# A decoder layer on one core: the feed-forward's first loads and norm moved into the last attention slots, and the last job's exponentials alternated between two pairs of PSUM banks

## The diff under test

Four things. The two first input groups of the feed-forward are loaded by SP ahead of its slot 63, into a buffer that now lies over the attention's input buffers (`srcs`), and their statistics, moments and scale factors are computed within slot 63: DVE's whole prologue stands there between the score maxima 1 and 2, POOL's two small operations after its first one. ScalarE's prologue (norm and high half of group 0) stands in slot 64 after the last exponential, ahead of the split of job 63's first half of the outputs. POOL's prologue (low half, then the residual sum) and SP's (turn, next load) stand after slot 64 and ahead of slot 65. And in slot 64, where no scores are computed, the shifted scores of odd p go to `score_bank` and not to `exp_bank`, so that TensorE waits for the exponential before the last one, not for the last. The weights of the feed-forward are loaded by SP after its slot 63.

```diff
@@ -43,9 +43,10 @@
 
 SQ, SK, SV, SO, XQ, XK, XV, XO = range(8)
 STACK_DMAS = 3 * FT // 2 + 1
-PREPARED = 33775
+PREPARED = 33839
 PREPARED_LATE = 528
 LEAD = 6
+SPARE = 2
 CTX_RINGS = 3
 
 
@@ -133,10 +134,13 @@
             att.slots(lambda s: att.sync(sp, s), 1, 2)
             prep.store_made(sp)
             att.load_context(sp)
-            att.slots(lambda s: att.sync(sp, s), 2, LAST)
+            att.slots(lambda s: att.sync(sp, s), 2, LAST - 1)
             mlp.load_first(sp)
+            att.slots(lambda s: att.sync(sp, s), LAST - 1, LAST)
+            mlp.load_made(sp)
+            att.slots(lambda s: att.sync(sp, s), LAST, LAST + 1)
             mlp.sync(sp, -1)
-            att.slots(lambda s: att.sync(sp, s), LAST, LAST + 2)
+            att.slots(lambda s: att.sync(sp, s), LAST + 1, LAST + 2)
             mlp.unrolled(sp, lambda i: mlp.sync(sp, i))
             mlp.await_stores(sp)
 
@@ -144,9 +148,11 @@
         def _(pool):
             prep.constants(pool)
             att.slots(lambda s: att.gpsimd(pool, s, prep.bo_done), -3, 0)
-            att.slots(lambda s: att.gpsimd(pool, s), 0, LAST)
+            att.slots(lambda s: att.gpsimd(pool, s), 0, LAST - 1)
+            att.slots(lambda s: att.gpsimd(pool, s, extra=mlp.first_deviations), LAST - 1, LAST)
+            att.slots(lambda s: att.gpsimd(pool, s), LAST, LAST + 1)
             mlp.gpsimd(-1)
-            att.slots(lambda s: att.gpsimd(pool, s), LAST, LAST + 2)
+            att.slots(lambda s: att.gpsimd(pool, s), LAST + 1, LAST + 2)
             mlp.steps(pool, mlp.gpsimd)
 
         @block.scalar
@@ -159,8 +165,8 @@
             att.slots(att.scalar, 0, 1)
             prep.projection_out(act)
             att.slots(att.scalar, 1, LAST)
-            mlp.scalar(-1)
-            att.slots(att.scalar, LAST, LAST + 2)
+            att.slots(lambda s: att.scalar(s, mlp.scalar), LAST, LAST + 1)
+            att.slots(att.scalar, LAST + 1, LAST + 2)
             mlp.steps(act, mlp.scalar)
 
         @block.vector
@@ -181,8 +187,8 @@
             att.slots(lambda s: att.vector(s, prep.ternary, first=True), 0, 1)
             att.slots(lambda s: att.vector(s, prep.tables_out), 1, 2)
             prep.mask_tables(dve)
-            att.slots(att.vector, 2, LAST)
-            mlp.vector(-1)
+            att.slots(att.vector, 2, LAST - 1)
+            att.slots(lambda s: att.vector(s, mlp.vector_first), LAST - 1, LAST)
             att.slots(att.vector, LAST, LAST + 2)
             mlp.steps(dve, mlp.vector)
 
@@ -531,9 +537,9 @@
 
 
 
-    def __init__(self, name, sb, sem):
+    def __init__(self, name, src, sb, sem):
         n = name
-        self.src = sb(n + "_src", [P, G, D])
+        self.src = src
         self.stats = sb(n + "_stats", [P, G, 6])
         self.mv = sb(n + "_mv", [P, G, 2])
         self.ve = sb(n + "_ve", [P, G])
@@ -608,9 +614,11 @@
 
     with ExitStack() as stack:
         sb, ps, sem = allocators(nc, stack, program)
+        reserved = sb("reserved_for_ffn", [P, 64])
+        srcs = sb("srcs", [P, 2, G, D])
         even_stk = sb("even_stk", [P, 2, 2, FT // 2, KT, T], F16)
-        even = Chain("even", sb, sem)
-        odd = Chain("odd", sb, sem)
+        even = Chain("even", srcs[:, 0], sb, sem)
+        odd = Chain("odd", srcs[:, 1], sb, sem)
         held = sb("held_wait", [P, 1])
         xn = sb("xn", [P, G, D])
         xs = sb("xs", [P, 2, G, D], F16)
@@ -748,7 +756,7 @@
                 load()
 
 
-        def pool_slot(pool, s, bias_done=None):
+        def pool_slot(pool, s, bias_done=None, extra=None):
             a, b = s.a, s.b
 
             def low(out, src, hi, hi_ready, lo_ready, count):
@@ -804,6 +812,8 @@
 
             low_context()
             low_outputs(a, s.out, 1)
+            if extra:
+                extra()
             low_norm()
             residual()
             if bias_done is None:
@@ -814,7 +824,7 @@
             deviations()
 
 
-        def act_slot(s):
+        def act_slot(s, extra=None):
             act = nc.scalar
             a, b = s.a, s.b
 
@@ -837,7 +847,7 @@
                     if p > 2 and p % 2:
                         act.wait_ge(b.pv_done, 4 * s.exp.k + (p - 3) // 2 + 1)
                     act.wait_ge(b.st_mm, 8 * s.exp.k + p + 1)
-                    act.activation(prob[:, p % 3], ebank[:, :, :], ACT.Exp, scale=EXP_SCALE).then_inc(b.exp_done, 1)
+                    act.activation(prob[:, p % 3], (sbank if s.max is None and p % 2 else ebank)[:, :, :], ACT.Exp, scale=EXP_SCALE).then_inc(b.exp_done, 1)
 
             def split_outputs(ch, job, kt):
                 if job:
@@ -919,6 +929,8 @@
             values_out(0)
             values_out(1)
             maxima_in()
+            if extra:
+                extra(-1)
             split_outputs(b, s.exp, 0)
             masked_weights()
 
@@ -1098,16 +1110,17 @@
                     return
                 if p == 0:
                     pe.wait_ge(b.m_in, 16 * (s.exp.k + 1))
-                if p:
-                    pe.wait_ge(b.exp_done, 8 * s.exp.k + p)
-                elif s.exp.cross:
+                bank, before = (sbank, 1) if s.max is None and p % 2 else (ebank, 1 if s.max is None else 0)
+                if p > before:
+                    pe.wait_ge(b.exp_done, 8 * s.exp.k + p - before)
+                elif p == 0 and s.exp.cross:
                     pe.wait_ge(ue_ready, 2 * s.exp.g + 2)
                 if s.exp.cross:
-                    add_mask(ebank, sh.maskBT)
+                    add_mask(bank, sh.maskBT)
                 for g in range(G):
                     for r in range(2):
                         rows = slice(HALF * r, HALF * (r + 1))
-                        last = pe.matmul(ebank[:, r, g * S:(g + 1) * S], b.stk[rows, s.exp.k % 2, 1, p % 4, p // 4, g * S:(g + 1) * S],
+                        last = pe.matmul(bank[:, r, g * S:(g + 1) * S], b.stk[rows, s.exp.k % 2, 1, p % 4, p // 4, g * S:(g + 1) * S],
                                          b.stk[rows, s.exp.k % 2, 0, p % 4, p // 4, g * S:(g + 1) * S], start=not s.exp.cross, stop=True, skip_group_check=True)
                 last.then_inc(b.st_mm, 1)
 
@@ -1289,12 +1302,14 @@
     TURN_BANK = (0, 1, 2, 0, 1, 2, 0, 1)
     with ExitStack() as stack:
         sb, ps, sem = allocators(nc, stack, program)
-        src = sb("ffn_src", [P, 2, G, D])
         stats = sb("ffn_stats", [P, G, 6])
         mv = sb("ffn_mv", [P, G, 2])
         ve = sb("ffn_ve", [P, G])
         rstd = sb("ffn_rstd", [P, G])
         nmr = sb("ffn_nmr", [P, G])
+        held = sb("ffn_held_wait", [P, 2, G + 1])
+        reserved = sb("ffn_reserved", [P, SPARE])
+        src = sb("ffn_src", [P, 2, G, D])
         xn = sb("ffn_xn", [P, G, D])
         xc = sb("ffn_xc", [P, 2, G, D])
         xs = sb("ffn_xs", [P, 2, G, D], F16)
@@ -1307,7 +1322,6 @@
         hnmr = sb("hnmr", [P, G])
         ghl = sb("ghl", [P, 2, FT, T], F16)
         y = sb("ffn_y", [P, 2, G, D])
-        held = sb("ffn_held_wait", [P, 2, G + 1])
         wfcT = sb("wfcT", [P, KT, F], F16)
         wpT = sb("wpT", [P, FT, D], F16)
         hbk = ps("hbk", [P, 2, HF])
@@ -1357,17 +1371,28 @@
                     sp.wait_ge(xc_ready, k + 2)
                     sp.dma_start(src[:, 1 - half], x2_group).then_inc(loaded[1 - half], 16)
 
+        def deviations(n):
+            pool = nc.gpsimd
+            pool.wait_ge(moments, n + 1)
+            pool.tensor_tensor(ve[:, :], mv[:, :, 1], sh.eps[:, :], ALU.add).then_inc(var_ready, 1)
+            pool.wait_ge(var_ready, n + 1)
+            wait(pool, xn_ready, 2 * n)
+            pool.tensor_tensor(rstd[:, :], ve[:, :], sh.mhalf[:, :], ALU.pow).then_inc(rstd_ready, 1)
+
+        def vector_first(dve, m):
+            if m == 1:
+                dve_body(-1)
+
+        def first_deviations():
+            deviations(0)
+
         def pool_body(i):
             pool = nc.gpsimd
             for half in range(2):
                 k = 2 * i + half
                 n, q = k + 1, k - 1
-                if here(n):
-                    pool.wait_ge(moments, n + 1)
-                    pool.tensor_tensor(ve[:, :], mv[:, :, 1], sh.eps[:, :], ALU.add).then_inc(var_ready, 1)
-                    pool.wait_ge(var_ready, n + 1)
-                    wait(pool, xn_ready, 2 * n)
-                    pool.tensor_tensor(rstd[:, :], ve[:, :], sh.mhalf[:, :], ALU.pow).then_inc(rstd_ready, 1)
+                if here(n) and not (isinstance(n, int) and n == 0):
+                    deviations(n)
                 if here(q):
                     pool.wait_ge(hmv_ready, 4 * (q + 1))
                     pool.tensor_tensor(hve[:, :], hmv[:, 1 - half, :, 1], sh.eps[:, :], ALU.add).then_inc(hve_ready, 1)
@@ -1519,9 +1544,14 @@
                             second(q, t)
 
         def load_first(sp):
-            sp.wait_ge(before.stored, 16 * (NG - 2))
+            sp.wait_ge(before.stored, 16 * (NG - 6))
+            for ch in (before.even, before.odd):
```

(5 more changed lines are left out.)

## The computation

```python
x = x + self_attention(layernorm(x))                  # 16 heads of 16, softmax(Q K^T / 4) V, then Wo and bias
x = x + cross_attention(layernorm(x), ctx, mask)      # masked scores are set to 1e-9, not to minus infinity
h = layernorm(x) @ ternary(W_fc).T                    # 256 -> 1024
h = layernorm(gelu(h)) * ln_w + ln_b
x = x + h @ ternary(W_proj).T                         # 1024 -> 256
```

## Baseline

| what | before |
| --- | --- |
| measured, median of 3 (lowest to highest) | 2356.61 us (2353.63 to 2359.61) |
| the profiled execution: its time, and the span of its core | 2356.74 us, 2354.6 us |
| PE busy | 2173.1 us (92%) |
| DVE, ACT, POOL busy | 1933.5 us (82%), 1593.2 us (68%), 1047.5 us (44%) |
| mean of the exponential (L840 ACT) | 1021 ns, 512 times |
| mean of POOL's low half of the feed-forward's norm (L1379) | 2133 ns, 32 times |
| POOL's sum for the feed-forward's residual (L1387) | 2357 ns, 32 times |
| granted TensorE clock, 1700 to 1720 us and 1720 to 1740 us | 0.91, 1.00 |

### One profiled run, no edit

One profiled execution on the slowest core, in us unless ns is written; L12 is line 12 of the kernel. 1 busy time (PEld: TensorE's weight loads), 2 busy tenths in 40 slices (PEclk: granted clock), 3 DMA queues, 4 the chain that ended last, 5 costly groups with the idle time before them and its releaser, 6 DMA issues.

```text
span 2354.6 us, 70175 instructions
## 1 busy us (share of the span) xinstructions
PE 2173.1 (92%) x29001; PEld 1443.3 (61%) x29001; DVE 1933.5 (82%) x3903; ACT 1593.2 (68%) x2351; POOL 1047.5 (44%) x849
## 2 busy tenths in 40 slices
PE   4689999999999999999999999999967999999998
PEld 2455566556656665666566656665545777777776
DVE  6788888888888888888888888887745887887877
ACT  4376666676667666766666666665536778788786
POOL 3244444544443444344434444454224555555543
PEclk9799999999999999999999999999979999999999
DMA  6567666666766667676666676776322433333332
GB/s 169 141 160 170 141 152 150 157 154 159 154 156 146 145 154 158 158 153 160 147 156 145 153 157 160 154 177 143 91 77 55 98 89 80 105 83 87 100 81 63
DMA packets 477595, 314.14 MB, mean 133 GB/s; under 512 B 292368, under 2 KB 427408, under 8 KB 477328
## 3 DMA queue, kind: packets, MB, share of 16 engines
q1 hardware_dynamic: 474224, 309.95, 56.1%
q10 hardware_dynamic: 3104, 0.34, 0.1%
HBM read 72.69 MB, written 51.38 MB: 53 GB/s over the span
## 4 chain that ended last, share of the span: by engine, by line
PE 65%; DVE 17%; ACT 7%; issue 7%; DMA 2%; SPq 1%; POOL 1%; ACTq 0%; DVEq 0%; POOLq 0%
PE product_bank L1149 14%; PE ybk L1487 9%; PE hbk L1513 9%; PE out_bank L1125 7%; PE tbk L1501 5%; ACT prob L840 4%; PE product_bank L1156 4%; PE score_bank L1073 4%; DVE out_bank L970 4%; PE score_bank L1092 3%; DVE odd_mx L936 3%; PE exp_bank L1110 3%; PE exp_bank L1073 3%; PE exp_bank L1210 3%; DVE att L985 2%
## 5 line engine op out<-in xcount | busy, mean ns | idle before, releaser
L840 ACT ACTIVATE prob<-exp_bank 128x1024 f32<-128x1024 f32 x512 | 522.6, 1021 | 261.9 <-PE exp_bank L1110 253.9
L756 POOL TENSOR_TENSOR xs<-xn,xs 128x1024 f16<-128x1024 f32 x64 | 138.8, 2169 | 626.6 <-ACT xs L864 626.6
L936 DVE TENSOR_REDUCE even_mx<-score_bank 128x8 f32<-128x1024 f32 x256 | 310.6, 1213 | 92.8 <-PE score_bank L1092 92.8
L936 DVE TENSOR_REDUCE odd_mx<-score_bank 128x8 f32<-128x1024 f32 x256 | 310.4, 1212 | 79.8 <-PE score_bank L1092 79.8
L830 ACT ACTIVATE qk<-product_bank,bcol 128x512 f16<-128x512 f32 x256 | 175.7, 687 | 222.6 <-PE product_bank L1149 210.6
L1471 DVE SCALAR_TENSOR_TENSOR ghl<-tbk,lnwc,ghl 128x512 f16<-128x512 f32 x256 | 188.1, 735 | 99.9 <-ACT ghl L1402 99.8
L1513 PE MATMUL hbk<-wfcT,ffn_xhl 128*128 128x512 f16 x1024 | 262.2, 379 | 6.4 <-ACT hid L1408 3.6
L1487 PE MATMUL ybk<-wpT,ghl 128*128 128x256 f16 x2048 | 260.4, 273 | 0.8 <-DVE ffn_y L1456 0.7
L1487 PEld LDWEIGHTS ybk<-wpT,ghl 128*128 128x128 f16 x2048 | 197.8, 98 | 66.2 <-DVE ghl L1471 0.9
L1402 ACT ACTIVATE ghl<-tbk,lnwc 128x512 f16<-128x512 f32 x256 | 173.9, 680 | 67.8 <-PE tbk L1501 67.8
L942 DVE SCALAR_TENSOR_TENSOR qk<-product_bank,bcol,qk 128x512 f16<-128x512 f32 x256 | 184.3, 740 | 31.6 <-ACT qk L830 31.5
(11 more groups left out here) (170 smaller groups left out, 4416.2 us busy)
## 6 DMA issues: line engine op xcount, KB each, us to landing
even_stk<-qk SPq DMA_DIRECT2D x384, 128.0 KB, 2.7
odd_stk<-qk SPq DMA_DIRECT2D x384, 128.0 KB, 2.8
x_scratch<-xn SPq DMA_DIRECT2D x64, 512.0 KB, 4.8
ctx_in<-in_ctx SPq DMA_DIRECT2D x32, 512.0 KB, 4.7
ffn_src<-x_scratch SPq DMA_DIRECT2D x32, 512.0 KB, 3.8
out<-ffn_y SPq DMA_DIRECT2D x32, 512.0 KB, 3.8
odd_src<-in_x SPq DMA_DIRECT2D x29, 512.0 KB, 5.5
even_src<-x_scratch SPq DMA_DIRECT2D x29, 512.0 KB, 5.8
```

The lines of the kernel that those rows point to most:

```text
L756: nc.gpsimd.tensor_tensor(out, src, hi, ALU.subtract).then_inc(lo_ready, 1)
L840: act.activation(prob[:, p % 3], ebank[:, :, :], ACT.Exp, scale=EXP_SCALE).then_inc(b.exp_done, 1)
L936: dve.tensor_reduce(a.mx[:, g * H:(g + 1) * H].rearrange("p (r e j) -> p r e j", r=2, e=2)[:, :, eight], sbank[:, :, :].rearrange("p r (j ...
```

## On the chip

Change in run time: -0.26%.

| | before | changed |
| --- | --- | --- |
| median (lowest to highest, 18 runs each) | 2356.34 us (2353.12 to 2359.78) | 2350.81 us (2346.61 to 2355.36) |
| ratio, 95% interval | | 0.9974 [0.9967, 0.9982] |
| the profiled execution: time, span | 2356.74 us, 2354.6 us | 2349.46 us, 2347.5 us |

What follows compares the result with a forecast made beforehand. TensorE (92% busy) was taken to bound the kernel, but VectorE at the attention's end; -11.0 + 3.1 + 1.1 + 1.1 = -5.7 us gave 2350.6 us, 8 times in 10 between 2346.5 and 2355.0.

Steps and rivals of the forecast that it cites:

- The gap ahead of slot 64: Between slot 63's weighted values and slot 64: the early load takes out VectorE's wait and prologue there, about 11.0 us less.
- The prologue within slot 63: VectorE's 4.6 us ahead of maximum 2, where 1.41 us were idle: slot 63 about 3.1 us longer, plus 1.1 for clock.
- the hole's term: Slot 63: TensorE's next scores wait for maximum 2 behind VectorE's moved prologue, about 3.1 us more.
- the clock's: Slot 63: the hole in TensorE's work may lower the granted clock for a few us, 1.1 us more.
- Two pairs of banks: Slot 64, first shifted score to last weighted values: 20.4 us become 16.8, bound by TensorE's own products, 3.6 us less.
- GpSimd's prologue ahead of the last output product: Job 63's output product starts 26.3 us after slot 64's first, not 25.2: the banks' 3.6 us and 1.1 more lost.
- the term of 1.1 us: Slot 64 to job 63's output product: net loss of 1.1 us after the banks' whole 3.6 us is lost again.
- from there on the feed-forward is as before: From job 63's output product on: the feed-forward unchanged, no time added or saved.

## Review

### Why the prediction came out right in its sum, and where a step of it failed

The forecast was 2350.6 us and the kernel took 2350.81 us. Its sum was -5.7 us against the measured -5.5 us (2350.81 - 2356.34). (From the 2356.61 us on record at the time, -5.7 us gives 2350.9 and not 2350.6.) Main cause, shown: the early load takes away the wait of 9.37 us that VectorE had for the feed-forward's first input. With that load alone, all else as before, VectorE began the feed-forward's statistics at once and the kernel took 2347.77 us, 9.0 us less than the 2356.73 us measured beside it. The exponentials' second pair of banks added a real 4.0 us (alone: 2351.99 against 2355.96 us). And the new places of the prologue gave more than the second of these back: with load and banks but the prologue between slots 63 and 64, where it was, the kernel took 2342.41 us, 13.6 us less than the kernel before measured beside it. The change brought 5.5, so the new places cost 8.0 us. With only GpSimd's prologue moved behind its last low half the gain was 10.0 us; with only VectorE's prologue, and the two small GpSimd operations that it waits for, put back between the slots, it was 9.2. By the medians these two places cost 4.4 and 3.7 us. Together that is 8.1 us, which leaves nothing measurable for the other places.

- **The gap ahead of slot 64.** Forecast: 11.0 us go. The time from the last weighted values of slot 63 to VectorE's transpose fell from 11.16 to 0.15 us, 11.01 us. Right.
- **The prologue within slot 63.** Forecast: 3.1 us for the hole in TensorE and 1.1 us for the granted clock. Slot 63 grew from 29.05 to 33.58 us, 4.53. Right, with a reserve: in the execution of the kernel in which only GpSimd's order differs, slot 63 has the same program and took 31.56 us. There the granted clock was 1.00 in the 7 us from within that hole on, against 0.76 in the changed kernel, and its one stretch of half clock lay ahead of the hole, as before the change. So in slot 63 the prologue cost 2.5 us where no half clock followed the hole and 4.5 us in the changed kernel's execution: the hole's term was somewhat too large and the clock's too small.
- **The same prologue between the slots.** Not in the forecast, and the better way: VectorE idles for 2.98 us anyway until the weighted values are done. Put back there, with the early load kept, the 4.6 us cost a gap of 1.97 us, and the kernel took 2347.49 us.
- **Two pairs of banks.** Forecast: slot 64 from 20.4 to 16.8 us. It took 15.78 us in the changed kernel, at a granted clock of 0.89 over the slot, and 16.72 with the banks alone, at 0.84, so the term was 1.0 us too small in the changed kernel. What set the clock there stays open: with one pair of banks in the changed kernel the slot had 0.75 and took 20.79 us. The Trainium skill's "Perfetto Trace Analysis", section "Matmuls", has independent matmul groups rotate through PSUM banks so that the emptying of one overlaps the next group's products; the trace agrees (ScalarE's wait ahead of the second exponential 0.20 us, not 1.56).
- **GpSimd's prologue ahead of the last output product.** Forecast: the product waits for ScalarE's prologue and then GpSimd's, and starts 26.3 us after slot 64's first score, where it was 25.2, so the banks' whole gain is lost and 1.1 us more. The chain is the one in the trace: ScalarE's prologue directly behind the last exponential, GpSimd's two operations of 2.12 and 2.34 us behind that, then the last low half. The product started 9.32 us behind the slot, close to the forecast's 9.5 (26.3 - 16.8). It started 25.10 us after the first score mainly because the slot itself was 1.0 us shorter than forecast: the banks' 4.65 us against 4.52 us of added wait (4.80 to 9.32). So the term of 1.1 us was -0.1 in the trace. With GpSimd's two operations behind that product's low half the wait was 4.83 us and the kernel took 2346.77 us; ScalarE's prologue, left in its new place, then cost nothing.
- **The step that failed: "from there on the feed-forward is as before".** From the output product to the first ybk product (`ybk` is the feed-forward's second matmul, the hidden products its first) it took 23.72 us before and 26.80 in the profiled execution after, 3.1 us more, 2.85 of them behind the second group's first hidden product. (In two other kernels with the same wait ahead of the output product it was 25.23 and 24.66 us.) There the granted clock was at its low level, 1.2 GHz:

```profile
1788.00:1794.00 6.00, 5.68 (x18) 3.24 (x19) 2.07 (x4) 2.22 (x4) 1.03 (x2) 0.50 0.27 85
```

That is the changed kernel's row by stretches (PE, PEld, DVE, ACT, POOL busy, then the granted clock, DMA share, GB/s); the kernel before has, in the same phase:

```profile
1798.00:1804.00 6.00, 5.92 (x39) 3.99 (x40) 3.58 (x10) 4.57 (x9) 0.86 (x1) 1.00 0.23 77
```

The waits ahead of it are the same (2.79 us in both), but the changed kernel idled TensorE 9.32 us ahead of the output product. All three profiled kernels with that wait of 9.3 us are slow here (6.32, 5.16 and 5.15 us from the hidden to the ybk product), and all five with 4.8 us are not (3.47 or 3.48). That is a pattern over eight executions and not an experiment on the clock.

The pieces of the profiled execution, slot 63, the gap, VectorE's start of slot 64, slot 64, the wait for the output product, from there to the first ybk product, and the rest: 4.53 - 11.01 + 0.01 - 4.65 + 4.52 + 3.08 - 0.19 = -3.7 us. The forecast had 4.2 for slot 63, -11.0 for the gap, 1.1 for slot 64 and the wait behind it together, and nothing for the feed-forward. Its two largest misses have opposite signs: 1.2 us too much for slot 64 with its wait, 3.1 us too little for the feed-forward. The median moved 5.5 us. What is between is within what the stretches of low clock and the start of the program change from run to run: the 18 executions of the changed kernel go from 2346.61 to 2355.36 us, the eight with a granted clock of 0.987 or 0.988 over the span from 2346.61 to 2349.48, the ten with 0.985 or 0.986 from 2350.30 to 2355.36. The median lies at the border of the two, so that the forecast meets it within 0.2 us is luck; that the change gains some us, far less than the 9 us of the load alone, is not. How often the low clock falls on slot 63 and on the feed-forward's start wasn't counted, so what share of these stretches the median holds stays open.

### What to carry to other kernels

Where a new stage's prologue is woven into the end of the old one, move the transfer early first, and let the work itself stand where its engine idles anyway: here the 4.6 us of VectorE cost 1.8 us between two slots and 2.5 to 4.5 us within one. Before work is put ahead of a stage on an engine that looks idle, look at what that stage's first instruction on that engine releases: two operations of an engine with 45% busy time held the last output product back by 4.5 us and ate the gain of a second pair of banks.

### What was not expected of the hardware

- The same program took 33.58, 33.67 and 31.56 us for slot 63: the first two executions had a stretch of half clock behind the prologue's hole, the third had none there. The Trainium skill's "TensorE: Matmul & The Clock Gate", section "What's actually happening", says that how many matmuls of one and the same kernel run at the low clock varies from run to run; the traces agree.
- The same hole of 2.82 us in TensorE's work, at the start of slot 63 in the same program, was followed at once by half clock in one execution (mask products 1.04 us) and not in another (0.61 us), where half clock came 2.4 us later. A difference of a few tenths of a per cent in the profile of one execution is thus no measure of such a change; pieces that a program shares (here 552.86 to 553.18 us from the first ybk product to the end in all eight) tell it from chance.
